# Message passing over five layers: one or two more tiles an iteration picked by products instead of gathered, and a rearranged start

## What was changed

In each iteration of layers 1 to 3 the first tile of quad 1 is picked and no longer gathered, in layer 4 the first two tiles of that quad. TensorE does these picks behind quad 6, for the next iteration, into a bank that quad 7's picks also use; VectorE compares the extra codes behind quad 3 and reduces the picked rows behind quad 7. In layer 0 the first MLP product and its GELU run three quads ahead and no longer two. The prologue loads and stores its 101 rows as 96 and 5, normalises x ahead of the edge work, makes the codes earlier, and moves the loads of the root matrices from ScalarE's queue to GpSimd's. The slices that spell out eight slots a tile select what they selected before.

```diff
+XQ = 1
+XT = 2
+CW = 2 * QE + XT * P
+BC = 2 * QT + XT
...
+def extra(layer):
+    return 0 if first_layer(layer) else XT if layer is LAST else 1
+
+def rows_landed(layer, it, u):
+    if u != XQ or first_layer(layer):
+        return (layer * NIT + it + 1) * (16 * QT)
+    if layer is LAST:
+        return (NIT * (QT + (DEPTH - 1) * (QT - 1)) + (it + 1) * (QT - XT)) * 16
+    return ((layer - 1) * NIT + it + 1) * (16 * (QT - 1)) + NIT * (16 * QT)
...
-            sp.dma_start(prep_i[:, :], dst_i).then_inc(s_edge, 16)
-            sp.dma_start(prep_dt[:, :], dst_t).then_inc(s_edge, 16)
-            sp.dma_start(xs[:, :, :], x_p).then_inc(s_x, 16)
-            sp.dma_start(prep_si[:, :], src_r).then_inc(s_edge, 16)
-            sp.dma_start(prep_ci[:, :], src_c).then_inc(s_edge, 16)
+            for rows_of in (slice(0, NB), slice(NB, NIT)):
+                sp.dma_start(prep_i[rows_of, :], dst_i[rows_of, :]).then_inc(s_edge, 16)
+            for rows_of in (slice(0, NB), slice(NB, NIT)):
+                sp.dma_start(prep_si[rows_of, :], src_r[rows_of, :]).then_inc(s_edge, 16)
+            sp.dma_start(prep_dt[:, :], dst_t).then_inc(s_cols, 16)
+            sp.dma_start(prep_ci[:, :], src_c).then_inc(s_cols, 16)
+            sp.wait_ge(s_zsrc, 1)
+            for m in range(B):
+                sp.dma_start(sums_rows(0, m, NROW), zero[:, :]).then_inc(s_put[m], 16)
+            for seg in range(NS):
+                sp.wait_ge(s_nodes, seg + 1)
+                sp.dma_start(table_p[:, columns(seg), :], nodes[:, columns(seg), :]).then_inc(s_tab, 16)
...
-            sp.dma_start(code_d[0:NIT, :], prep_sc[:, :]).then_inc(s_cstored, 16)
+            for rows_of in (slice(0, NB), slice(NB, NIT)):
+                sp.dma_start(code_d[rows_of, :], prep_sc[rows_of, :]).then_inc(s_cstored, 16)
             sp.dma_start(code_d[NIT:NIT + 2, :], prep_sc[0:2, :]).then_inc(s_cstored, 16)
-            sp.wait_ge(s_cstored, 32)
-
-            sp.wait_ge(s_zsrc, 1)
-            for m in range(B):
-                sp.dma_start(sums_rows(0, m, NROW), zero[:, :]).then_inc(s_put[m], 16)
+            sp.wait_ge(s_cstored, 48)
...
+                    elif u == 5 and not first_layer(layer):
+                        sp.wait_ge(s_pickx, (layer - 1) * NIT + it + 2)
+                        sp.nop(nofuse=True)
+                        load_extra_code(it + 2)
...
+            pool.wait_ge(s_clear, 1)
+            for c in range(JC):
+                pool.dma_start(root_all[c * F:(c + 1) * F, :, c * F:(c + 1) * F],
+                               root_W.rearrange("d i o -> i d o")).then_inc(s_mixw, 16)
+                pool.dma_start(root_all[JB:JB + 1, :, c * F:(c + 1) * F],
+                               root_b.rearrange("(a d) f -> a d f", a=1)).then_inc(s_mixw, 16)
...
-                        for k in range(QT):
+                        for k in range(extra(layer) if u == XQ else 0, QT):
...
+            act.dma_start(xs[:, :, :], x_p).then_inc(s_x, 16)
...
-                                   pm[u % 2][0:rowsn, :]).then_inc(s_mev, 1)
+                                   pm[u % 2][0:rowsn, 0:QT * F * S]).then_inc(s_mev, 1)
...
+                hidden1(2, 0)
 
                 def first(it, u):
                     v = (u + 1) % U
                     hidden2(it * U + u + 1, v, None if opening(it) and u + 1 < HQ else it + (u + 1) // U)
-                    hidden1(it * U + u + 2, u)
+                    hidden1(it * U + u + 3, u + 1)
...
+                        if k == 1 and not first_layer(layer):
+                            pe.wait_ge(s_zmx, (layer - 1) * NIT + it + 1)
...
+                def pick_extra(layer, it):
+                    pe.wait_ge(s_pickx, (layer - 1) * NIT + it + 1)
+                    pe.wait_ge(s_zm[1], (layer * NIT + it) * 2)
+                    pe.nop(nofuse=True)
+                    for t in range(extra(layer)):
+                        for j in range(JG):
+                            for c in range(PIECES):
+                                last = nc.tensor.matmul(
+                                    pz[0][:, t * ZW:(t + 1) * ZW], pickx[:, j, t * P:(t + 1) * P],
+                                    pieces[:, j, c, :], start=j == 0 and c == 0, stop=j == JG - 1 and c == PIECES - 1)
+                    last.then_inc(s_zx, 1)
+                def pick_next_extra(layer, it, u):
+                    if u == U - 2 and not closing(it):
+                        pick_extra(layer, it + 1)
...
+                    pick_extra(layer, 0)
...
+                hidden1(2, 2, 0, 0)
                 pe.wait_ge(s_pieces, 1)
 
                 def first(it, u):
                     n = it * U + u
                     hidden2(n + 1, u + 1)
-                    v, rnd = ahead(0, it, u, 2)
-                    hidden1(n + 2, v, v // HQ, rnd)
+                    v, rnd = ahead(0, it, u, 3)
+                    hidden1(n + 3, v, v // HQ, rnd)
...
+                        pick_next_extra(layer, it, u)
...
+            dve.memset(zero[:, :], 0.0).then_inc(s_zsrc, 1)
+            dve.memset(nodeT[:, :, :], 1.0)
+            dve.wait_ge(s_x, 16)
+            norm(1)
+            for seg in range(NS):
+                nc.vector.tensor_scalar(nodes[:, columns(seg), :], nodes[:, columns(seg), :], 0.0, None,
+                                        ALU.max).then_inc(s_nodes, 1)
 
             dve.wait_ge(s_edge, 64)
             link(nc.vector.tensor_copy(prep_f[:, :, :].rearrange("n t e -> n (t e)"), prep_i[:, :]))
             link(nc.vector.tensor_reduce(prep_t[:, 0, :], prep_f[:, :, :], axis=AX.X, op=ALU.min))
             nc.vector.tensor_reduce(prep_h[:, 0, :], prep_t[:, 0, :].rearrange("n (h t) -> n h t", h=LH),
                                     axis=AX.X, op=ALU.min).then_inc(s_base, 1)
...
+            link(nc.vector.tensor_copy(prep_sf[:, 0, :], prep_si[:, :]))
+            split(prep_sf[:, 0, :], prep_sf[:, 1, :], prep_sf[:, 2, :], J)
+            split(prep_sf[:, 2, :], prep_sf[:, 3, :], prep_sf[:, 4, :], BG)
+            link(nc.vector.tensor_scalar(prep_sf[:, 5, :], prep_sf[:, 3, :], float(P), None, ALU.mult))
+            nc.vector.tensor_tensor(prep_sc[:, :], prep_sf[:, 5, :], prep_sf[:, 1, :], ALU.add).then_inc(s_codes, 1)
             link(nc.vector.tensor_reduce(prep_t[:, 1, :], prep_f[:, :, :], axis=AX.X, op=ALU.max))
+            dve.wait_ge(s_cols, 32)
             link(nc.vector.tensor_copy(prep_df[:, :], prep_dt[:, :]))
-
...
-                        dve.wait_ge(s_xj[u], (layer * NIT + it + 1) * (16 * QT))
+                        dve.wait_ge(s_xj[u], rows_landed(layer, it, u))
+                        if u == XQ and not first_layer(layer):
+                            dve.wait_ge(s_xrx, (layer - 1) * NIT + it + 1)
...
+                def compare_extra(n):
+                    dve.wait_ge(s_codex, (n + 1) * 16)
+                    for j in range(JG):
+                        last = nc.vector.tensor_scalar(pickx[:, j, :], codex[:, :], jbase[:, j:j + 1], None, ALU.is_equal)
+                    last.then_inc(s_pickx, 1)
+                def reduce_extra(layer, it):
+                    n = (layer - 1) * NIT + it
+                    nx = extra(layer)
+                    nc.vector.tensor_tensor(
+                        hotbx[:, 0:nx, :], iotap[:, 0:BG].unsqueeze(1).to_broadcast([P, nx, BG]),
+                        bcode[:, bass.ds(it * BC + 2 * QT, nx)].unsqueeze(2).to_broadcast([P, nx, BG]),
+                        ALU.is_equal).then_inc(s_hotbx, 1)
+                    dve.wait_ge(s_zx, n + 1)
+                    dve.wait_ge(s_hotbx, n + 1)
+                    nc.vector.tensor_tensor(
+                        zm[:, 0:nx, :, :], pz[0][:, 0:nx * ZW].rearrange("p (t b f) -> p t b f", t=nx, f=F),
+                        hotbx[:, 0:nx, :].unsqueeze(3).to_broadcast([P, nx, BG, F]), ALU.mult).then_inc(s_zmx, 1)
+                    dve.wait_ge(s_zmx, n + 1)
+                    nc.vector.tensor_reduce(xj[:, XQ, 0:nx, 0:F], zm[:, 0:nx, :, :].rearrange("p t b f -> p t f b"),
+                                            axis=AX.X, op=ALU.add).then_inc(s_xrx, 1)
                 def picked(layer, it, u):
-                    if u == 1 and not first_layer(layer):
+                    if u == 3 and not first_layer(layer):
+                        compare_extra((layer - 1) * NIT + it + 1)
+                    elif u == 7 and not first_layer(layer) and not closing(it):
+                        reduce_extra(layer, it + 1)
+                    elif u == 2 and first_layer(layer) and opening(it):
+                        compare_codes(0, 0)
+                    elif u == 3 and first_layer(layer) and opening(it):
+                        compare_extra(0)
...
+                cut_table(0, link)
+                compare_codes(1, 0)
+                dve.wait_ge(s_mixw, 16 * 2 * JC)
...
+                    reduce_extra(layer, 0)
```

More of the change, by code:

```diff
@@ L22 @@
 NIT = -(-E // (U * QE))
+NB = NIT // 16 * 16
 NQ = NIT * U
@@ L170, in gnn_program @@
```

(104 more changed lines are left out.)

46 lines of the change are left out of this document (19 added, 27 removed).

## The computation

```python
h = jnp.maximum(_layernorm(x), 0.0)
# network 0: a 16 x 16 matrix for each edge, from an MLP, the same in all four layers
w = (gelu(gelu(attr6 @ kW1 + kb1) @ kW2 + kb2) @ kW3 + kb3).reshape(-1, 16, 16)
for i in range(4):
    msg = jnp.einsum('ei,eio->eo', h[src], w)
    agg = segment_sum(msg, dst) * inv_deg
    h = gelu(agg + h @ root_W[i] + root_b[i])
x = x + h
h = jnp.maximum(_layernorm(x), 0.0)
# network 1: a 16 x 16 matrix for each edge, linear in its 8 attributes
msg = jnp.einsum('ea,aoi,ei->eo', attr8, weight_matrix, h[src])
x = x + relu(segment_sum(msg, dst) + bias)
```

## Where the time went without the edit

| | |
|---|---|
| median of 3 executions | 16271.68 us (16271.4 to 16275.65) |
| the profiled execution | 16275.99 us, span 16274.1 us |
| TensorE (PE) busy | 15039.5 us, 92% |
| TensorE weight loads (PEld) | 13215.4 us, 81% |
| VectorE (DVE) busy | 9146.0 us, 56% |
| ScalarE (ACT) busy | 4159.5 us, 26% |
| GpSimd (POOL) busy | 11841.7 us, 73% |
| chain that ended last, by engine | PE 35%, POOL 29%, issue 16%, DMA 11%, DVE 6% |
| gathers (L643) | 12524, 945 ns each, and 4402.3 us idle ahead of them, 3981.9 us of it "issue" |

### Its profile

How to read it: one execution, slowest core, us unless ns; L and a number is a source line. 1 busy time by engine, 2 the same in 40 slices (tenths; PEclk the granted TensorE clock), 3 DMA queues, 4 the chain that set the end, 5 groups by cost and what they waited for, 6 DMA issues and landing times.

```text
span 16274.1 us, 467024 instructions
## 1 busy us (share of the span) xinstructions
PE 15039.5 (92%) x161382; PEld 13215.4 (81%) x161382; DVE 9146.0 (56%) x24121; ACT 4159.5 (26%) x11154; POOL 11841.7 (73%) x12538
## 2 busy tenths in 40 slices
PE   5999999999999999999999999999999988888887
PEld 4777777777888888888888888888888876666666
DVE  4444444445565555655555655555555655555555
ACT  2333333333111111111111111111111123333333
POOL 4767767676777777767777776777777767777777
PEclk9999999999999999999999999999999999888888
DMA  2222222222333333333333333333333321111111
GB/s 72 69 68 69 69 68 69 68 69 78 86 86 86 86 86 86 87 90 87 86 86 86 86 86 89 86 86 86 87 86 86 87 51 21 21 21 21 21 21 26
DMA packets 1305408, 1141.11 MB, mean 70 GB/s; under 512 B 536016, under 2 KB 879529, under 8 KB 1304989
## 3 DMA queue, kind: packets, MB, share of 16 engines
q1 hardware_dynamic: 903106, 1036.38, 22.5%
q0 software_dynamic: 400768, 103.40, 7.1%
q10 hardware_dynamic: 1472, 0.47, 0.0%
HBM read 905.90 MB, written 233.11 MB: 70 GB/s over the span
## 4 chain that ended last, share of the span: by engine, by line
PE 35%; POOL 29%; issue 16%; DMA 11%; DVE 6%; another core or an unknown queue 1%; ACT 1%; DVEq 0%; SPq 0%; POOLq 0%; ACTq 0%
POOL xj L643 29%; PE pm L990 10%; DMA xj<-table,idxh 10%; PE pz L1074 9%; PE ph L968 4%; PE ph L1074 4%; PE ph L961 3%; DVE xb L1406 2%; PE phalf L978 2%; DMA idxh<-in_src_h 1%; PE phalf L1012 1%; DVE pick L1457 1%; DVE z L1388 1%; PE phalf L1019 1%
## 5 line engine op out<-in xcount | busy, mean ns | idle before, releaser
L643 POOL DMA_INDIRECT xj<-table,idxh x12524 | 11839.2, 945 | 4402.3 <-issue 3981.9
L1074 PE MATMUL pz<-pieces,pick 128*128 128x224 bf16 x42420 | 4509.6, 263 | 7.5 <-issue 2.6
L1074 PEld LDWEIGHTS pz<-pieces,pick 128*128 128x128 bf16 x42420 | 4056.1, 100 | 469.6 <-issue 425.9
L990 PE MATMUL pm<-xb,h2e 128*128 128x128 f32 x25856 | 3644.6, 284 | 480.4 <-DVE xb L1406 471.9
L990 PEld LDWEIGHTS pm<-xb,h2e 128*128 128x128 f32 x25856 | 3145.9, 192 | 971.2 <-DVE xb L1406 809.1
L774 ACT COPY mom<-pm 128x512 f32<-128x512 f32 x3232 | 1890.8, 585 | 7980.2 <-PE pm L990 7882.4
L1074 PE MATMUL ph<-pieces,pick 128*128 128x224 bf16 x33936 | 3638.1, 264 | 75.7 <-DVE pieces L1451 75.7
L1074 PEld LDWEIGHTS ph<-pieces,pick 128*128 128x128 bf16 x33936 | 3285.9, 101 | 232.1 <-issue 183.5
L1406 DVE TENSOR_TENSOR xb<-xj,phot 128x512 f32<-128x512 f32 x4040 | 2744.8, 679 | 1298.1 <-DMA xj<-table,idxh 1281.2
L1405 DVE COPY hot<-phot 128x32 f32<-128x32 f32 x3232 | 619.8, 192 | 3679.9 <-DMA xj<-table,idxh 3556.9
L1457 DVE TENSOR_SCALAR pick<-code,jbase 128x512 bf16<-128x512 f16 x6377 | 1987.3, 381 | 2.7 <-DMA code<-code_d 2.7
(11 more groups left out here) (122 smaller groups left out, 6537.4 us busy)
## 6 DMA issues: line engine op xcount, KB each, us to landing
h2e<-h_d SPq DMA_DIRECT2D x2428, 256.0 KB
h_d<-h2e SPq DMA_DIRECT2D x812, 256.0 KB, 2.1
xj<-table,idxh POOLq DMA_INDIRECT x12524
code<-code_d SPq DMA_DIRECT2D x912, 128.0 KB
idxh<-in_src_h SPq DMA_DIRECT2D x1012, 8.0 KB
sums_d<-sums SPq DMA_DIRECT2D x1010, 6.4 KB
at6h<-in_attr6h SPq DMA_DIRECT2D x816, 12.0 KB
at8h<-in_attr8h SPq DMA_DIRECT2D x204, 64.0 KB
```

Of the source, the lines that this page charges most:

```text
L643: pool.indirect_dma_start(xj[:, u, k, 0:F], None, table[:, :], bass.IndirectOffsetOnAxis(ap=idxh[:, u // HQ, u % HQ * QT + k:u % HQ * QT + ...
L990: last = nc.tensor.matmul(pm[u % 2][0:n, t * F * S:(t + 1) * F * S], lhs(t), xb[:, u % 4, t, :, :].rearrange("p i s -> p (i s)"), start=Tr ...
L1074: last = nc.tensor.matmul(pzk[k][t // 2][:, t % 2 * ZW:(t % 2 + 1) * ZW], pick[:, k, j, t * P:(t + 1) * P], pieces[:, j, c, :], start=j == ...
```

## Forecast, written ahead of the run

TensorE was taken to bound layer 0 and, in place of GpSimd's gathers, layers 1 to 3. The sum 60 - 200 - 110 - 75 = -325 us gave about 15,950 us, between 15,800 and 16,150.

## Measured

New time over old: 0.9673, so faster.

The changed kernel takes 15740.21 us (median of 4, 15739.33 to 15740.68) against 16271.54 us before: 0.9673 of the time, 95% interval 0.9656 to 0.969, or 531 us less.

What follows compares the result with a forecast made beforehand.

Steps and rivals of the forecast that it cites:

- forecast +60 us: Layers 1 to 3: TensorE takes over as the bound at an expected 30.5 us an iteration, about +60 us over 303 iterations.
- The failed step: Layers 1 to 3: TensorE's 28.6 us plus 2.17 us gives 30.8 us, against GpSimd's 30.3 us falling to 29.1 us.
- forecast -200 us: Last layer: 30.6 us an iteration falls to 28.6 us with 22 gathers and two picks; 101 times 2.0 us, -200 us.
- forecast -110 us: Layer 0: first product a step further ahead removes TensorE's wait for the late GELU; 1.1 us an iteration, -110 us.
- the slow products: Layer 0: behind the 0.36 us wait, eight products of 1.16 us run once at 1.98 us, counted in each iteration's gain.
- forecast -75 us: Prologue: split transfers and new order bring the first gather some 75 us forward, against waits of 92.85 and 10.33 us.
- The forecast of the other side: Layers 1 to 3: VectorE's duties keep TensorE waiting 1.8 us an iteration; some +650 us, near 16,800 us; chance of slower 0.06.

## Review

### Why the prediction was wrong in size

The direction was right; the time was not: 15,950 us was forecast, 15,800 at the least, and 15,740 us measured. Most of the miss is one term.

**The main cause of the outcome.** GpSimd issued 24 gathers an iteration at 1.25 us each in layers 1 to 4, one behind the other, and that set those layers' pace. In a middle layer before the change (7200 to 9900 us) 2159 gathers fill 2700 us, and no idle time ahead of them is longer than 0.3 us (busy us, mean ns, then the idle time and what ended it):

```profile
L643 POOL DMA_INDIRECT xj<-table,idxh x2159 | 2042.6, 946 | 658.0 <-issue 623.9 <-PE pm L990 23.8 <-DMA idxh<-in_src_h 10.4
```

One gather less in layers 1 to 3 and two in the last took 382 us off them, and 379 of these came back when only these tiles were gathered again (16114.87 us). They came back just as well (16118.92 us) when the tiles were picked, by 21 products each on TensorE, *and* gathered, so what pays is the missing gather and not a fuller TensorE or its clock. The prologue gave 79 us more and layer 0 76.

**Layers 1 to 3: forecast +60 us, measured -137 us.** The failed step is a sum: TensorE's 28.6 us of busy time an iteration and 2.17 us for the picked tile would make 30.8 us and pass GpSimd's 30.3 us. The mechanism was right, TensorE is the new bound: in layer 1 its chain of waits holds no other engine, and with a second tile picked these layers grew by 203 us each. Its work was mis-sized, by about 1 us an iteration. In layer 2 an iteration takes 29.55 us (2800 us for 2179 gathers, 23 an iteration), TensorE idles for none of it, and a picked tile costs 2.02 us when TensorE is the bound. So the work before was 27.5 us and not 28.6, and with the picked tile TensorE stays below the 30.0 us that GpSimd needed for 24 gathers. (The 30.3 us were read from a stretch, 6820 to 9920 us, that holds the end of a layer at 7071 us; a layer lasts some 35 us longer than its 101 iterations.)

The records overlap: a pick is recorded as 2.17 us, while the next group starts 2.02 us behind it. Rows of the changed kernel's timeline show it (7005.75 - 7003.74 = 2.01 us):

```profile
7003.74 2.17 PE L1121 MATMUL pz<-pieces,pick 128*128 128x224 bf16 x21
7005.75 1.07 PE L1035 MATMUL pm<-xb,h2e 128*128 128x128 f32 x8
7006.66 2.18 PE L1121 MATMUL pz<-pieces,pick 128*128 128x224 bf16 x21
```

The eight moment products behind them take 0.91 us from their start to the next one's, and are recorded at 1.07 us; behind a wait they were recorded at 1.16 us before the change. Recorded time is thus more than the work needs, and the more so the more TensorE waits. Two kernels in which TensorE has the same work show that: before the change, and with the extra tiles neither gathered nor picked (2800 us of a middle layer each; PE, PEld, DVE, ACT and POOL busy, then clock, DMA share and GB/s):

```profile
7100.00:9900.00 2800.00, 2656.57 (x30264) 2507.39 (x30262) 1674.91 (x4667) 513.94 (x1308) 2117.81 (x2239) 1.00 0.36 86
```

```profile
6900.00:9700.00 2800.00, 2727.88 (x31491) 2609.86 (x31490) 1747.21 (x4859) 535.94 (x1362) 2116.70 (x2237) 1.00 0.41 90
```

At 24 and 23 gathers an iteration these are 28.5 and 28.0 us of recorded time for the same products, with TensorE idle 143 and 72 us. Where all of the 1.1 us between 28.6 and 27.5 lies was not traced further. The Trainium skill, page "Perfetto Trace Analysis", section "Identifying the Most-Contended Engine", says that matmul busy time is not a good measure of how close a kernel is to roofline, because pipelined instructions look smaller in the trace. The trace agrees that it is no good measure, but here the error is the other way: the records add up to more than the work.

An iteration lasts as long as the fuller engine needs. Without the tile's gather GpSimd needs 28.8 us and no longer 30.0, as the kernel with the tile neither gathered nor picked shows (2237 gathers in 2800 us); with its pick TensorE needs 29.55. These three layers took 9211 us before, 8836 us with the tile left out and 9074 us with it picked: the pick gave 239 of the 375 us back.

**The last layer: forecast -200 us, measured -245 us.** The sum took 28.6 us an iteration, more than the 28.0 us that it gave GpSimd, for fear that two more picks would make TensorE the bound: that was the step that failed. GpSimd still paces the layer: 22 gathers at 1.25 us are 27.5 us, and the layer took 2811.3 / 101 = 27.8 with its end counted in. TensorE, with both picks and at a clock of 1.00, is busy 2509 of 2600 us, or 26.5 us an iteration; the 25.8 us to which the forecast added 4.3 had been run at a mean clock of 0.89. With the two tiles neither gathered nor picked the layer took 2803.6 us, so the picks cost some 8 us, no more than executions of one kernel differ by. The clock did rise, from 0.89 to 1.00, with TensorE's waits for the spread rows (`xb`) down from 358.7 us in 2600 to 87.3 us in 2500; but that was not the gain, since with 24 gathers the layer took 3056 to 3058 us at 0.89, at 0.90 and at 0.96.

**Layer 0: forecast -110 us, measured -76 us.** The mechanism held: with the first product two quads ahead again layer 0 took 58 us longer, and the wait of 0.36 us for ScalarE's GELU was back. The mis-sized term is the slow products behind it. One row of eight products at 1.98 us was read as what each iteration pays; it was a passing fall of the clock, whose mean over the layer is 1.00. In the kernel before, the same wait came in the next iterations with the products at 1.16 us. The row of one of them, and then the busy times around the slow one (of PE, PEld, DVE, ACT and POOL, then the granted clock, the DMA share and GB/s), with the clock at 0.66 from 2019.3 to 2022.6 us:

```profile
2056.42 1.16 PE L968 MATMUL ph<-w,h1t 128*128 128x128 f32 x8 [0.36 <-ACT h1t L756]
```

```profile
2012.00:2019.00 7.00, 6.64 (x68) 5.04 (x67) 6.76 (x17) 2.94 (x7) 5.47 (x6) 1.00 0.32 90
2019.30:2022.60 3.30, 3.30 (x22) 3.03 (x22) 1.59 (x5) 1.83 (x4) 2.66 (x3) 0.66 0.07 8
```

The step is worth 0.58 us an iteration, and not 1.1; the forecast also had no place for the new wait of 0.25 us for `xb` that came with it. Of the other 18 us of layer 0 some 10 may lie, by an estimate, in an earlier start of its gathers; none of them was isolated.

**The prologue: forecast -75 us, measured -79 us.** Right, and the split is the cause of 64 of them: with order and queues as changed but the 101 rows in one transfer, VectorE waited 66.47 us again ahead of its first work on them.

**The forecast of the other side** (VectorE's new duties keep TensorE waiting, some +650 us) did not come about: TensorE's idle time in layer 2 is nil.

### What to carry to other kernels

A tile that either of two engines can make is priced on both: on the pacing engine by its rate (here 1.25 us a gather), on the other by the step from start to start of groups that run back to back (2.02 us a pick), and not by recorded busy time, which grows with the waits. The gain ends where the second engine becomes the bound, so the split is set for each stage by itself: the last layer took two tiles for some 8 us, while a second tile cost layers 1 to 3 610 us together. Before a slow row is multiplied by its iterations, the same row is looked up in the iterations beside it, and a rate is read from a stretch that holds no layer's end.

### What the runs showed of the hardware

Transfers of 101 rows moved at 25 to 32 GB/s for some 60 us in the kernel that moved them at once. From 16 to 70 us its DMA engines had a mean busy share of 0.06, about one in sixteen:

```profile
16.00:70.00 54.00, 0.00 (x0) 0.00 (x0) 7.94 (x8) 0.28 (x1) 0.00 (x0) 1.00 0.06 26
```

With the same rows as 96 and 5, most slices of the loads moved at over 200 GB/s, all loads together. The Trainium skill, page "DMA: Bandwidth & Descriptors", section "Why a DMA increments its semaphore by 16 and not by 1", says that such a transfer is shared among the largest number of engines, up to 16, that divides the slowest dimension of both its sides; 101 is a prime, which leaves one engine. The share of 0.06 and the two rates agree with that.

The granted clock in the last layer was higher the less TensorE idled: 0.89 with 24 gathers and eight picks an iteration and 4.3 us of it idle (2229 of 2600 us busy, 13300 to 15900 us), 0.95 with 22 gathers and eight picks (3.3 us), 0.96 with 24 gathers and ten picks (2.2 us), 1.00 with 22 gathers and ten picks (1.0 us). These are means: in the kernel before a pick of that layer was recorded at 4.10 us at a granted clock of 0.50, and at 2.17 us at 1.00. With 24 gathers the time of the layer stayed within 3 us at clocks of 0.89, 0.90 and 0.96.
